# A gated attention and FFN kernel: prologue laid out token tile by token tile, filler matmuls ahead of value tile 0, value tile 4 moved

## The chip, the cores and the metric

One Trainium2 chip, eight cores, one launch. Each core works alone on its own share of the problem; nothing is sent between cores. The metric is the device time of the slowest core, in microseconds, as the median of the runs. Cores 0 to 3 are one die, cores 4 to 7 the other.

## The reference

For a batch of four sequences of 1024 tokens of width 512:

```
xn  = layernorm(x)
s   = attention(xn)          # 16 heads of 32, causal, ALiBi bias, softmax, then Wo and bo
y   = down(silu(gate(xn)) * up(xn))      # FFN 1408 wide, 4-bit packed weights with group scales
g   = silu(y / rms(y))
out = x + s * g
```

Core 2b + e computes the outputs of every second 128-token tile of sequence b, and needs keys and values of all eight tiles of that sequence.

## The kernel before, in words

Matmuls are fp16 in split form: each f32 operand is written as a high half and a low half, and a product is three fp16 matmuls (high x high, high x low, low x high). ScalarE writes each high half (`w_to_hi`, `unit_to_hi`, `first_read`), VectorE or GpSimd each low half (`w_to_lo`, `unit_to_lo`, `read`, `qk_to_lo`, `dec_to_lo`). A product of depth 512 is thus 12 matmuls of 512 columns, called a piece here.

The kernel has two stages. The **prologue** loads tokens and weights, normalises the eight token tiles, turns them with TensorE (`("x", t)`, four 128x128 f32 transposes into one of two PSUM banks `pt`), and computes the eight value tiles (`("v", t)`, `vals<-work`), the queries and keys of the first four heads (`("qk", 0..2)`) and the first four turned groups of FFN weights (`("dec", 0..3)`). Then 64 attention **steps** run, each with scores, softmax, transposes and values of one query tile of one head, and with parts of the FFN and of the other projections laid between them by a plan (`fill_plan`). The first of these parts is gate tile 0, at whose start TensorE waits for the low halves of all four groups dec 0 to 3 (`weights_ready`, lines 665 to 672).

Every engine's order is written out by hand. TensorE follows the list `PROLOGUE` (line 153) behind 11 warm-up matmuls on zeros (`WARM_UP`, line 787). ScalarE follows the same list with the weight splits set between (line 933 on), VectorE a list of its own (line 1125 on), GpSimd another (line 594 on): the powers of the variances, the normalising of two odd tiles, the bias, the diagonal scale tiles (`lay_scales`), then the low halves of qk 0, qk 1, dec 0, qk 2, dec 1, scale tiles, dec 2, scale tiles, dec 3, scale tiles. The eight pieces' results go to two PSUM banks `work` in turn: a piece waits until the piece two before it has been read. Transposes do the same with the two banks `pt` (`unit_free`, line 637).

Value tile 0 has an order of its own (L693): first the four high x high products, k by k as the high halves of the weights come, then low x high, then high x low.

All loads go through SyncE's queue in the order: tokens 0, tokens 1, identity, the four k parts of the value weights (256 KB each), tokens 2 and 3, tokens 4 and 5 (512 KB each), the query and key weights of group 0, tokens 6 and 7, then small tensors and the packed FFN weights. The same queue later gathers q and k of a head (`q<-qk_nat`, `k<-qk_nat`, eight transfers), once their halves are written; the first scores wait for them.

`token_stats(j)` on VectorE takes the statistics of the tiles of load j (one BATCH_NORM_STATS and one aggregate for each tile, then one base for the load), `token_scales(j)` on GpSimd raises it to -1/2, `normalise(t)` applies it.

Of the kernel before, what the change touches and what calls it, by code (L numbers as in the profile page):

```python
# [25 lines left out]
P = 128  # L26
# [78 lines left out]
WARM_UP = 11  # L105


def gated_attention_ffn(nc, x, wqkv, colb_t, bv, wo, bo, gu_packed, gu_scales, dn_packed, dn_scales,
                        dist_t, col_t, ident_t, out):
    S, D = x.shape  # L110
    KT = D // P
    NT = S // P
# [9 lines left out]
    X_LOADS = [(0,), (1,)] + [(t, t + 1) for t in range(2, NT, 2)]  # L122
# [24 lines left out]
    for _, _, _, ng in batches:  # L147
# [5 lines left out]
    PROLOGUE = [("x", 0), ("x", 1), ("v", 0), ("v", 1), ("x", 2), ("x", 3), ("v", 2), ("v", 3), ("x", 4), ("x", 5),  # L153
                ("qk", 0), ("x", 6), ("x", 7), ("v", 4), ("qk", 1), ("dec", 0), ("qk", 2), ("dec", 1), ("v", 5),
                ("dec", 2), ("v", 6), ("dec", 3), ("v", 7)]
# [72 lines left out]
    with ExitStack() as ctx:  # L228
# [209 lines left out]
        def _(sp):  # L438
            def load_x(j):
                a, e = X_LOADS[j][0], X_LOADS[j][-1] + 1  # L440
                sp.dma_start(x_buf[:, a:e, :], x_t[:, a:e, :]).then_inc(x_in[j], 16)
# [13 lines left out]
            load_x(2)  # L455
            load_x(3)
            load_w(0)
            load_x(4)
# [50 lines left out]
        def _(pool):  # L509
# [6 lines left out]
            def normalise(t):  # L516
                pool.wait_ge(rstd_done, load_of[t] + 1)
                nc.gpsimd.tensor_scalar(x_buf[:, t, :], x_buf[:, t, :], mv[:, t, 0:1], rstd[:, t:t + 1],
                                        ALU.subtract, ALU.mult).then_inc(xn_done[t], 1)
# [75 lines left out]
            for j, tiles in enumerate(X_LOADS):  # L595
                token_scales(j)
                if j >= 3:
                    normalise(tiles[1])
# [37 lines left out]
        def _(pe):  # L636
# [153 lines left out]
            for kind, i in PROLOGUE:  # L790
                if kind == "x":
                    pe.wait_ge(xn_done[i], 1)
                    fill_transposes(unit[kind, i], lambda k: x_buf[:, i, k * P:(k + 1) * P], KT)
                elif kind == "dec":
                    turn_weights(i)
                else:
                    piece(kind, i)
# [35 lines left out]
        def _(act):  # L833
# [99 lines left out]
            for k in range(KT - 1):  # L933
                w_to_hi("v", k)
            for kind, i in PROLOGUE:
                if kind == "x":
                    unit_to_hi(unit[kind, i], xT[:, 0, :, i * P:(i + 1) * P], KT * P, KT)
                elif kind == "dec":
                    dec_to_hi(i)
                else:  # L940
                    first_read(kind, i)
                if (kind, i) == ("x", 0):
                    w_to_hi("v", KT - 1)
                if (kind, i) == ("x", 3):
                    w_to_hi(0, 0)
                    w_to_hi(0, 1)
                elif (kind, i) in (("v", 5), ("v", 6)):
                    w_to_hi(1, i - 5)
# [26 lines left out]
        def _(dve):  # L975
# [156 lines left out]
            w_to_lo("v", 0)  # L1132
            w_to_lo("v", 1)
            prologue_lo("x", 0)
            w_to_lo("v", 2)
            w_to_lo("v", 3)
            prologue_lo("x", 1)
            token_stats(2)
            prologue_lo("v", 0)
            normalise(2)  # L1140
            normalise(3)
            prologue_lo("x", 2)
            prologue_lo("x", 3)
            token_stats(3)
            prologue_lo("v", 1)
            normalise(4)
            token_stats(4)
            prologue_lo("v", 2)
            w_to_lo(0, 0)
            w_to_lo(0, 1)  # L1150
            prologue_lo("v", 3)
            prologue_lo("x", 4)
            prologue_lo("x", 5)
            normalise(6)
            nc.vector.tensor_copy(ident16[:, :], ident[:, :]).then_inc(ident16_done, 1)
            dve.wait_ge(small_in, 32)
            nc.vector.tensor_tensor(colb[:, :], colb[:, :], col[:, 8:16], ALU.mult).then_inc(colb_done, 1)
            decode(0, 0)
            prologue_lo("x", 6)
            prologue_lo("x", 7)  # L1160
            decode(0, 1)
            prologue_lo("v", 4)
            decode(1, 0)
            decode(1, 1)
            prologue_lo("v", 5)
# [95 lines left out]
```

## Time and profile before

| | |
|---|---|
| runs | 260.82, 261.91, 300.58 us; median 261.91 |
| profiled execution | 260.92 us, slowest core 3 with a span of 259.1 us |
| spans of the eight cores | 257.5 to 259.1 us |
| TensorE busy (matmul) | 244.0 us, 94% of the span |
| VectorE, ScalarE, GpSimd busy | 196.2, 175.1, 123.5 us (76, 68, 48%) |
| share of the chain that ended last | TensorE 82%, ScalarE 5%, issue 4%, VectorE 3%, DMA 3% |

The time of the execution lies 1.8 us above its longest span. In a timeline row stand the start, the duration from first start to last end, the engine, line, operation, names and shapes, the count, and in brackets the idle time before and what ended it. In a row of a stretch stand for each engine the busy time with its count, then the granted clock of TensorE as a share of 2.4 GHz, the DMA engines' busy share and GB/s.

### The profile page before, as it was taken

The page shows a single profiled execution, that of the slowest core. Times are in us where ns is not written, and L with a number is a line of the kernel's source. Part 1 is how long each engine was busy: PE and PEld are TensorE (multiplying, and loading weights), DVE is VectorE, ACT ScalarE, POOL GpSimd, SP SyncE. Part 2 cuts the span into 40 slices and gives each one's busy share as a digit, 9 for nine tenths or more (in the row PEclk, how much of TensorE's full clock was granted, in tenths as well). Part 3 has the DMA queues.
Part 4 walks back from the last instruction along what each step waited for, and adds up shares of the span by engine and source line. Part 5 has one row for each costly group of instructions (what it writes and reads, how often), then busy time and mean ns, then how long its engine had stood idle before and what let it go on. Part 6 is the DMA issues. An engine that isn't in the chain of part 4 may idle for free.

```text
span 259.1 us, 5454 instructions; the slowest of 8 cores (257.5 to 259.1 us)
## 1 busy us (share of the span) xinstructions
PE 244.0 (94%) x1931; PEld 144.9 (56%) x1931; DVE 196.2 (76%) x430; ACT 175.1 (68%) x314; POOL 123.5 (48%) x141
## 2 busy tenths in 40 slices
PE   8498989999897999999999999999999999999993
PEld 3143544466564666656666666565666656666541
DVE  4558896677799998777878779897879668777244
ACT  3414457568978798866887887968686668678220
POOL 2013978806757366723145864656141140305782
PEclk9779999999999999999999999999999999999999
DMA  7899101220202020232011020202042110400004
GB/s 189 246 292 298 38 0 51 71 58 6 61 3 62 3 61 4 68 102 52 19 45 42 21 60 5 63 6 58 10 136 100 44 51 13 162 3 1 3 1 162
DMA packets 14763, 17.28 MB, mean 67 GB/s; under 512 B 3088, under 2 KB 9360, under 8 KB 14608
## 3 DMA queue, kind: packets, MB, share of 16 engines
q1 hardware_dynamic: 14736, 16.93, 22.7%
q8 instruction: 16, 0.26, 0.4%
q14 instruction: 11, 0.09, 0.1%
HBM read 9.58 MB, written 1.05 MB: 41 GB/s over the span
## 4 chain that ended last, share of the span: by engine, by line
PE 82%; ACT 5%; issue 4%; DVE 3%; DMA 3%; POOL 1%; SPq 1%; ACTq 0%; DVEq 0%; POOLq 0%
PE work L655 47%; PE pt L647 14%; PE ops L760 7%; PE longs L740 4%; PE pt L676 3%; DMA h_region<-in_wqkv 3%; PE work L693 2%; PE longs L774 2%; PE shorts L740 2%; ACT pt_sb L844 1%; PE work L774 1%; PE shorts L774 1%; POOL wgu_sb L532 1%; ACT wqkv_sb L837 1%; DVE pt_sb L1008 1%
## 5 line engine op out<-in xcount | busy, mean ns | idle before, releaser
L1008 DVE SCALAR_TENSOR_TENSOR pt_sb<-pt,pt_sb 128x512 f16<-128x512 f32 (+1 forms) x96 | 54.9, 598 | 26.9 <-ACT pt_sb L844 26.6
L655 PE MATMUL work<-xT,wgu_sb 128*128 128x512 f16 x264 | 64.5, 379 | 0.3 <-POOL wgu_sb L532 0.3
L844 ACT ACTIVATE pt_sb<-pt 128x512 f16<-128x512 f32 (+1 forms) x96 | 46.5, 517 | 13.5 <-PE pt L647 13.4
L868 ACT ACTIVATE scores_sb<-scores_sb,mn 128x256 f32<-128x256 f32 (+1 forms) x64 | 52.8, 825 | 2.5 <-DVE mn L1062 2.4
L647 PE MATMUL pt<-ident,scores_sb 128*128 128x128 f32 x320 | 46.1, 274 | 0.7 <-ACT x_region L881 0.4
L647 PEld LDWEIGHTS pt<-ident,scores_sb 128*128 128x128 f32 x320 | 37.3, 141 | 12.5 <-issue 3.3
L551 POOL TENSOR_TENSOR x_region<-ident,scales_in 128x512 f16<-128x512 f16 (+2 forms) x36 | 34.5, 969 | 20.4 <-DVE code_bits L1039 14.2
L655 PEld LDWEIGHTS work<-xT,wgu_sb 128*128 128x128 f16 x264 | 23.6, 98 | 21.7 <-issue 0.8
L655 PE MATMUL work<-xT,wqkv_sb 128*128 128x512 f16 x144 | 35.1, 379 | 0.6 <-issue 0.6
L1062 DVE CUSTOM_DVE_ANT_0 scores_sb<-longs,dist 128x1024 f32<-128x1024 f32 (+1 forms) x32 | 34.6, 1082 | 0.0
L655 PE MATMUL work<-wqkv_sb,h_region 128*128 128x512 f16 x132 | 31.4, 379 | 0.0
L760 PEld LDWEIGHTS ops<-vals,pt_sb 128*128 128x128 f16 x640 | 28.0, 97 | 4.5
L760 PE MATMUL ops<-vals,pt_sb 128*128 128x66 f16 x640 | 29.8, 193 | 0.0
L574 POOL TENSOR_TENSOR h_region<-th,h_region 128x512 f16<-128x512 f32 x11 | 12.7, 1158 | 34.5 <-ACT h_region L916 34.5
L655 PE MATMUL work<-wqkv_sb,xT 128*128 128x512 f16 x84 | 19.3, 380 | 1.1 <-DVE xT L1006 1.1
L655 PEld LDWEIGHTS work<-xT,wqkv_sb 128*128 128x128 f16 x144 | 13.1, 98 | 12.9 <-issue 0.8
L524 POOL TENSOR_TENSOR qk_nat<-tf,qk_nat 128x512 f16<-128x512 f32 x12 | 14.8, 1235 | 10.4 <-ACT qk_nat L863 10.4
L655 PEld LDWEIGHTS work<-wqkv_sb,h_region 128*128 128x128 f16 x132 | 12.0, 98 | 11.6
L1062 DVE CUSTOM_DVE_ANT_0 scores_sb<-shorts,dist 128x256 f32<-128x256 f32 (+1 forms) x32 | 17.6, 548 | 0.1
L740 PE MATMUL longs<-k,q 128*128 128x512 f16 x64 | 17.3, 353 | 0.0
L532 POOL TENSOR_TENSOR wgu_sb<-x_region,wgu_sb 128x512 f16<-128x512 f32 (+1 forms) x14 | 15.4, 1099 | 3.6 <-ACT wgu_sb L884 3.6
L562 POOL TENSOR_TENSOR xo<-ored,rsum 128x128 f32<-128x128 f32 x16 | 6.7, 420 | 20.0 <-DVE ored L1071 19.9
(86 smaller groups left out, 335.7 us busy)
## 6 DMA issues: line engine op xcount, KB each, us to landing
k<-qk_nat SPq DMA_DIRECT2D x64, 64.0 KB, 2.0
h_region<-in_wqkv SPq DMA_DIRECT2D x12, 256.0 KB, 7.1
q<-qk_nat SPq DMA_DIRECT2D x64, 32.0 KB, 1.9
x_region<-in_x SPq DMA_DIRECT2D x3, 512.0 KB, 9.5
x_region<-in_wo SPq DMA_DIRECT2D x1, 1024.0 KB, 5.5
x_region<-in_x SPq DMA_DIRECT2D x1, 1024.0 KB, 5.0
out<-x_region SPq DMA_DIRECT2D x4, 256.0 KB, 2.2
code_region<-in_gu_packed SPq DMA_DIRECT2D x1, 704.0 KB, 9.1
```

What stands on the lines that cost most here:

```text
L524: nc.gpsimd.tensor_tensor(qk_nat[:, buf, 1, cols], tf[:, i % 2, :], qk_nat[:, buf, 0, cols], ALU.subtract).then_inc(qk_lo, 1)
L532: nc.gpsimd.tensor_tensor(lo, staged[:, n % 2, 0:dec_width(d)], hi, ALU.subtract).then_inc(dec_lo, 1)
L551: nc.gpsimd.tensor_tensor(diag[k % 2][:, q * n * P:(q + 1) * n * P].rearrange("p (b e) -> p b e", b=n), ident16[:, :].unsqueeze(1).broadca ...
L574: nc.gpsimd.tensor_tensor(hT[i][:, 1, :], th[:, i % 2, :], hT[i][:, 0, :], ALU.subtract).then_inc(h_lo, 1)
L647: mm = nc.tensor.transpose(pt[u % 2][:, i * P:(i + 1) * P], source(i), ident[:, :])
L655: mm = nc.tensor.matmul(dst, *terms[i], start=(i == 0), stop=(i == n - 1))
L740: mm = nc.tensor.matmul(slots[s % 2][:, c:e], q4[:, h % 2, i * P:(i + 1) * P], k4[:, h % 2, c:e], start=True, stop=True)
L760: mm = nc.tensor.matmul(dst, pt_sb[:, place, c, b * P:(b + 1) * P], vals[:, t, h, :], start=(t == 0 and c == 0), stop=(t == 2 * i + 1 and ...
L844: nc.scalar.activation(dst, src, ACT.Copy, scale=scale).then_inc(unit_hi, 1)
L868: nc.scalar.activation(scores_of[n], scores_of[n], ACT.Exp, bias=mn[:, s % 4:s % 4 + 1], scale=-1.0).then_inc(exp_done, 1)
L1008: nc.vector.scalar_tensor_tensor(out=dst, in0=src, scalar=scale, in1=hi, op0=ALU.mult, op1=ALU.subtract).then_inc(unit_lo, 1)
L1062: nc.vector.tensor_tensor_reduce(scores_of[n], slots[s % 2][:, 0:WIDTH[n]], dist[:, S - WIDTH[n]:S], -SLOPES[s // QT] / QK_SCALE ** 2, 3e3 ...
```

## The change

Tokens 2 to 5 are loaded in four transfers of 256 KB instead of two of 512 KB, and have statistics and powers one by one. Fourteen more matmuls on zeros (`BRIDGE`) are issued between the transposes of token tile 1 and value tile 0. `("v", 4)` stands ahead of `("x", 6), ("x", 7)`, and `("v", 5)` directly behind them, ahead of `("qk", 1)`. On ScalarE the high halves of tokens 0 and 1 come ahead of the value weights' k 1 to 3, and the splits of the query and key weights come behind value tile 2. On VectorE the order is written anew, as shown. On GpSimd the tiles that it normalises are 5 and 7 as before.

```diff
+BRIDGE = 14
-    X_LOADS = [(0,), (1,)] + [(t, t + 1) for t in range(2, NT, 2)]
+    X_LOADS = [(t,) for t in range(6)] + [(6, 7)]
     PROLOGUE = [..., ("x", 4), ("x", 5),
-                ("qk", 0), ("x", 6), ("x", 7), ("v", 4), ("qk", 1), ("dec", 0), ("qk", 2), ("dec", 1), ("v", 5),
+                ("qk", 0), ("v", 4), ("x", 6), ("x", 7), ("v", 5), ("qk", 1), ("dec", 0), ("qk", 2), ("dec", 1),
                 ("dec", 2), ("v", 6), ("dec", 3), ("v", 7)]
...
             load_w("v")
-            load_x(2)
-            load_x(3)
+            for j in range(2, 6):
+                load_x(j)
             load_w(0)
-            load_x(4)
+            load_x(6)
...
                 token_scales(j)
-                if j >= 3:
-                    normalise(tiles[1])
+                if j >= 5:
+                    normalise(tiles[-1])
...
             for kind, i in PROLOGUE:
+                if (kind, i) == ("v", 0):
+                    for _ in range(BRIDGE):
+                        nc.tensor.matmul(longs[:, 0:512], pt_sb[:, 0, 0, 0:P], pt_sb[:, 0, 0, :], ...)
...  ScalarE
-            for k in range(KT - 1):
-                w_to_hi("v", k)
-            for kind, i in PROLOGUE:
...
-                if (kind, i) == ("x", 0):
-                    w_to_hi("v", KT - 1)
-                if (kind, i) == ("x", 3):
-                    w_to_hi(0, 0)
-                    w_to_hi(0, 1)
-                elif (kind, i) in (("v", 5), ("v", 6)):
-                    w_to_hi(1, i - 5)
+            w_to_hi("v", 0)
+            prologue_hi("x", 0)
+            prologue_hi("x", 1)
+            for k in range(1, KT):
+                w_to_hi("v", k)
+            prologue_hi("v", 0)
+            prologue_hi("x", 2)
+            prologue_hi("v", 1)
+            prologue_hi("x", 3)
+            prologue_hi("v", 2)
+            w_to_hi(0, 0)
+            w_to_hi(0, 1)
+            prologue_hi("v", 3)
+            for item in PROLOGUE[8:]:
+                prologue_hi(*item)
+                if item in (("v", 5), ("v", 6)):
+                    w_to_hi(1, item[1] - 5)
...  VectorE
             w_to_lo("v", 0)
+            prologue_lo("x", 0)
+            prologue_lo("x", 1)
             w_to_lo("v", 1)
-            prologue_lo("x", 0)
             w_to_lo("v", 2)
             w_to_lo("v", 3)
-            prologue_lo("x", 1)
             token_stats(2)
-            prologue_lo("v", 0)
+            token_stats(3)
             normalise(2)
             normalise(3)
+            prologue_lo("v", 0)
+            token_stats(4)
             prologue_lo("x", 2)
+            token_stats(5)
             prologue_lo("x", 3)
-            token_stats(3)
             prologue_lo("v", 1)
             normalise(4)
-            token_stats(4)
             prologue_lo("v", 2)
             w_to_lo(0, 0)
             w_to_lo(0, 1)
+            token_stats(6)
+            prologue_lo("x", 4)
             prologue_lo("v", 3)
-            prologue_lo("x", 4)
+            normalise(6)
             prologue_lo("x", 5)
-            normalise(6)
-            nc.vector.tensor_copy(ident16[:, :], ident[:, :]).then_inc(ident16_done, 1)
             ...  colb
+            nc.vector.tensor_copy(ident16[:, :], ident[:, :]).then_inc(ident16_done, 1)
             decode(0, 0)
+            prologue_lo("v", 4)
             prologue_lo("x", 6)
             prologue_lo("x", 7)
             decode(0, 1)
-            prologue_lo("v", 4)
+            prologue_lo("v", 5)
             decode(1, 0)
             decode(1, 1)
-            prologue_lo("v", 5)
```

## Rows read from the trace of the kernel before

**Rows 1.** The spans and granted TensorE clock of the cores, the longest and one more.
```profile
core 3: 259.1 us, clock 0.986
core 6: 258.4 us, clock 0.984
```
**Rows 2.** Busy time by stretch, core 3, from the start of gate tile 0.
```profile
49.77:259.10 209.33, 201.94 (x1737) 125.34 (x1737) 162.07 (x363) 151.73 (x274) 98.61 (x116) 1.00 0.16 47
```
**Rows 3.** Timeline, core 3, TensorE to 21 us.
```profile
1.21 4.87 PE L788 MATMUL longs<-pt_sb 128*128 128x512 f16 x11 [1.21 <-DVE pt_sb L1126]
...
6.95 0.66 PE L647 MATMUL pt<-ident,x_region 128*128 128x128 f32 x4 [0.22 <-DVE x_region L991]
11.14 5.30 PE L693 MATMUL work<-wqkv_sb,xT 128*128 128x512 f16 x12 [3.54 <-ACT xT L844]
...
18.92 1.04 PE L647 MATMUL pt<-ident,x_region 128*128 128x128 f32 x8
```
**Rows 4.** Busy time by stretch with the granted clock, core 3.
```profile
6.10:9.50 3.40, 1.28 (x8) 0.81 (x8) 1.15 (x2) 0.43 (x1) 0.21 (x1) 1.00 0.81 158
...
11.10:16.25 5.15, 5.11 (x13) 1.81 (x14) 4.07 (x9) 1.11 (x2) 0.70 (x1) 0.50 0.94 290
```
**Rows 5.** Timeline, core 3, ScalarE.
```profile
11.29 0.63 ACT L837 ACTIVATE wqkv_sb<-h_region 128x512 f16<-128x512 f32 x1 [0.21 <-DMA h_region<-in_wqkv]
...
19.61 1.08 ACT L844 ACTIVATE xT<-pt 128x512 f16<-128x512 f32 x2
```
**Rows 6.** Timeline, core 3, VectorE.
```profile
4.36 0.68 DVE L980 BATCH_NORM_STATS2 stats<-x_region 128x6 f32<-128x512 f32 x1
...
5.37 0.54 DVE L991 TENSOR_SCALAR x_region<-x_region,mv,rstd 128x512 f32<-128x512 f32 x1
...
9.73 0.69 DVE L997 SCALAR_TENSOR_TENSOR wqkv_sb<-h_region,wqkv_sb 128x512 f16<-128x512 f32 x1 [2.24 <-ACT wqkv_sb L837]
...
20.23 1.29 DVE L1006 TENSOR_TENSOR xT<-pt,xT 128x512 f16<-128x512 f32 x2 [1.51 <-ACT xT L844]
```
**Rows 7.** DMA, core 3: load of tokens 2, 3; size, us to landing.
```profile
x_region<-in_x SPq DMA_DIRECT2D x1, 512.0 KB, 8.8
```
**Rows 8.** Timeline, core 3, TensorE from value tile 2 to gate tile 0.
```profile
21.07 0.38 PE L655 MATMUL work<-wqkv_sb,xT 128*128 128x512 f16 x1 [1.12 <-DVE xT L1006]
...
28.00 2.75 PE L655 MATMUL work<-xT,wqkv_sb 128*128 128x512 f16 x12 [0.58 <-issue]
...
37.51 0.38 PE L676 MATMUL pt<-x_region,code_bits 128*128 128x128 f16 x4 [0.70 <-issue]
...
48.76 0.27 PE L740 MATMUL shorts<-k,q 128*128 128x256 f16 x1
...
49.77 0.59 PE L655 MATMUL work<-xT,wgu_sb 128*128 128x512 f16 x2 [0.31 <-POOL wgu_sb L532]
```
**Rows 9.** Timeline, core 3, GpSimd: low halves of qk 2 and of dec 3.
```profile
42.02 1.16 POOL L524 TENSOR_TENSOR qk_nat<-tf,qk_nat 128x512 f16<-128x512 f32 x1 [1.00 <-ACT qk_nat L863]
...
48.47 1.15 POOL L532 TENSOR_TENSOR wgu_sb<-x_region,wgu_sb 128x512 f16<-128x512 f32 x1 [0.59 <-ACT wgu_sb L884]
```
**Rows 10.** Timeline, core 3, SyncE's queue: tokens 2 to 5, gather of k.
```profile
3.99 1.84 SPq L441 DMA_DIRECT2D x_region<-in_x  x2
...
42.45 2.43 SPq L496 DMA_DIRECT2D k<-qk_nat  x4
```
**Rows 11.** Timeline, core 6, TensorE: tokens 0 and 1, value tile 0, gate tile 0.
```profile
6.89 0.63 PE L647 MATMUL pt<-ident,x_region 128*128 128x128 f32 x4 [1.47 <-DVE x_region L991]
7.79 0.92 PE L647 MATMUL pt<-ident,x_region 128*128 128x128 f32 x4 [0.27 <-DVE x_region L991]
11.26 4.53 PE L693 MATMUL work<-wqkv_sb,xT 128*128 128x512 f16 x12 [2.54 <-ACT xT L844]
...
49.06 1.24 PE L655 MATMUL work<-xT,wgu_sb 128*128 128x512 f16 x5 [0.31 <-POOL wgu_sb L532]
```
**Rows 12.** Busy time by stretch, core 6: while tile 1 is turned.
```profile
8.25:8.75 0.50, 0.47 (x3) 0.07 (x1) 0.09 (x1) 0.00 (x0) 0.00 (x0) 0.50 0.87 152
```

More of the change, by code:

```diff
@@ L790, in _ @@
             for kind, i in PROLOGUE:
+                if (kind, i) == ("v", 0):
+                    for _ in range(BRIDGE):
+                        nc.tensor.matmul(longs[:, 0:512], pt_sb[:, 0, 0, 0:P], pt_sb[:, 0, 0, :], start=True, stop=True)
                 if kind == "x":
@@ L932, in _, with prologue_hi @@
             nc.scalar.activation(mn[:, 0:1], neghalf[:, 0:1], ACT.Exp).then_inc(table_loaded, 1)
-            for k in range(KT - 1):
-                w_to_hi("v", k)
-            for kind, i in PROLOGUE:
+            def prologue_hi(kind, i):
                 if kind == "x":
```

## The prediction, made before the changed kernel was run

> **What bounds the kernel now.** I read the cores' spans first, then the busy times by stretch, then the timelines of TensorE, ScalarE, VectorE and GpSimd up to gate tile 0.
>
> From the start of gate tile 0 to the end core 3 takes 209.3 us, at full clock, with TensorE busy for 201.9 [rows 2]. Core 6 starts gate tile 0 at 49.06 and has a span of 258.4 [rows 1, 11]: again 209.3. So behind that point all cores run the same course, nothing there is touched by the change, and the only number to forecast is when each core starts gate tile 0. Every microsecond of it counts in full, and the slowest core decides.
>
> Ahead of it, core 3 has three losses. Tiles 0 and 1 are turned by 7.6, then TensorE sits idle for 3.54 us until value tile 0 starts at 11.14 [rows 3]. The granted clock was 1.00 up to 9.5, fell in that idle time, and value tile 0's twelve matmuls ran at 0.50, which is 1.2 GHz [rows 4]: 5.1 us to the next piece, where twelve at full clock take 2.59 (2.75 from first start to last end, less one latency of 0.38, is 2.37 for eleven, 0.216 each) [rows 8]. Then 1.12 us are lost ahead of value tile 2, 0.58 ahead of qk 0, 0.70 ahead of dec 0, and 0.31 ahead of gate tile 0 [rows 8].
>
> **Part 1: ScalarE's order and the filler.** Tile 0's high half no longer stands behind the weights' k 1 and 2, so value tile 0 is ready up to k 2 by about 10.6. Its last high x high product still needs k 3, whose transfer is not moved: high half from 11.29 to 11.92 [rows 5]. The 14 fillers start when tile 1 is turned, at 7.6. At full clock they take 14 x 0.216 = 3.0 us, to 10.6, and nobody waits for them. If they hold the clock, the nine matmuls from k 3 on end at 11.95 + 9 x 0.216 = 13.9 and value tile 1 at 16.5. Before, value tile 1 ended and tile 2's transposes started at 18.92 [rows 3]. So the gain is 2.4 us here. One end of the range is the filler at half clock throughout, 14 x 0.427 = 6.0 us (0.427 from the warm-up, ten gaps in 4.87 less a latency of 0.6 [rows 3]); that is rival C.
>
> **Part 2: statistics one by one.** Two tiles' load landed 8.8 us after issue, at 12.8 [rows 7, 10]; half of it can be no later, so tile 2 costs VectorE at most 0.2 us of waiting behind the weights' last low half at 12.6. Two more transfers cost SyncE about 0.9 us of issue by the 1.84 for two [rows 10]; the weights of group 0 behind them are split 5 us after they used to be issued and landed, so this is hidden. On VectorE one tile costs 1.01 us from statistics to base (4.36 to 5.37), normalising 0.54, a low half 0.69 [rows 6]. Run in the new order: statistics 2 and 3 to 14.65, normalise 2, 3 with the powers on GpSimd to 16.1, value tile 0's low half to 16.8, statistics 4 to 17.8, tile 2's low half to 18.5. Tile 2's high half starts 0.7 us after the transposes and takes half of 1.08 [rows 3, 5]: 16.5 + 1.2 = 17.7. So VectorE now ends last, by 0.8 us, and value tile 2 starts at 18.6 instead of 21.07: 2.5 us gained. Statistics 4 stand in that path; if VectorE is late, this is what is late next. Value tile 3 then waits for value tile 1's low half, due at 20.9, while value tile 2 runs to 21.2: covered by 0.3 us.
>
> **Part 3: from value tile 2 to the end of qk 2.** In the new order TensorE has seven pieces (values 2, 3, qk 0, values 4, 5, qk 1, 2) of 2.59, twice eight transposes at 0.87, and dec 0 at 0.2: 20.1 us. The wait for the splits of group 0 (0.58) goes, as VectorE has them at 23.9 against 24.7. Value tile 4 needs value tile 3's low half, by my list at 26.8 against 27.3. The wait of dec 0 for the scale tiles (0.70) goes, as value tile 5 now fills it: tile 7's low half and the decode end near 33.7, GpSimd's last scale tile near 35.8, dec 0 is due at 35.9. So qk 2 ends at 38.7 instead of 40.5. Only 1.8 of the 2.5 us show there, because one piece more stands ahead of it.
>
> **Part 4: from qk 2 to gate tile 0.** What is left for TensorE is dec 1, 2, 3 and two value tiles, 5.8 us, to 44.5. Two things come in beside. The scores need k and q: the gather of q follows qk 1's low half (near 38.6), eight issues take 2.5 + 2.4 us [rows 10], landing near 45.0, so the scores lose about 0.5. And gate tile 0 needs dec 3's low half. GpSimd started qk 2's low half 1.5 us after qk 2 ended and then has in order four low halves at 1.16 and two scale tiles at 1.04 (the low halves from [rows 9], 1.04 from the pair that GpSimd lays in 2.08): 1.5 + 6.7 + 0.14 = 8.4 us, gate tile 0 at 47.1. Before, 9.3 us lay between the two, with GpSimd idle for 0.59 ahead of the last of them [rows 9]; now it is GpSimd, not TensorE, that ends last, and 2.1 us of TensorE's lead are lost there.
>
> **Sum for core 3.** To value tile 2 the change gains 2.5 us (parts 1 and 2), from there to the end of qk 2 it loses 0.7 (20.1 instead of 19.4: one piece more, two waits less), and in the tail it gains 0.9 (8.4 instead of 9.3). 49.77 - 2.7 = 47.1. Bounds: 1.5 (every VectorE cover in parts 2 and 3 fails by half a microsecond) to 4.0 (GpSimd's chain is 1.3 us shorter). Span 256.4.
>
> **The slowest core.** Core 6 is not like core 3. Its transposes came 1.47 us after the warm-up, and its clock fell to 0.50 while tile 1 was being turned, at or before 8.25, not in the long idle time behind [rows 11, 12]. The filler starts at 8.7 and can't undo that. It begins at half clock and has to bring it back. Before, the clock came back within value tile 0, whose twelve took 4.5 us. I take half of the fillers at half clock: 7 x 0.427 + 7 x 0.216 = 4.5 us, to 13.2; the ends are none (11.7) and all (14.7). Value tiles 0 and 1 add 5.2, then 2.15 to value tile 2 (as from 18.92 to 21.07 [rows 3, 8]), then 28.5 as in core 3: gate tile 0 at 49.05, as before. So core 6 gains nothing, and becomes the slowest with 258.3. What a core does there hangs on how long the tokens took to land and when the clock was granted, so it is not always core 6; with eight cores I expect one like it in most runs.
>
> The Trainium skill (TensorE: Matmul & The Clock Gate, Part 4: PE-mode transpose) says that transposes don't count as TensorE's activity as matmuls do. Core 6's clock, falling while it transposed, agrees; core 3's, which stayed at 1.00 through its own, doesn't show it. By that rule alone more cores than one would start the filler at half clock, which is rival C's case; it raises C by a few points.
>
> Span 258.3 plus the 1.8 us outside it (260.92 - 259.1) is 260.1 us against 260.92 in the profiled execution, and 1.8 under the median of 261.91, which lies 1.0 above that execution.
>
> **Rivals.**
> - B, all cores hold the clock. Then cores 3 and 6 look alike, the span is 256.4 to 257.0, the time 258.2 to 258.8. For it: the other cores, read in the same way, had 1.00 until tile 1 was turned, as core 3 had [rows 4]. Against it: core 6.
> - C, slower: the slowest core runs the filler at half clock and starts value tile 0 late. With all 14 at half clock core 6 has gate tile 0 at 50.6, span 259.8, time 261.6; if value tile 0 is at half clock as well, 2.5 more, 264.1. It decides once 11 of the 14 are at half clock (8.7 + 11 x 0.427 + 3 x 0.216 = 14.0, gate tile 0 at 49.9, where core 3 was). Against it: 4.9 us of warm-up had been enough to have the clock up for the transposes [rows 3, 4].
> - D, the gain drowns in the tail: VectorE's new order makes value tile 4 or dec 0 wait, or GpSimd's low halves slip, by 2 us in all cores. Time 260.9, no change. For it: three covers of only 0.1 to 0.5 us in part 3.
>
> **How the numbers follow.** Forecast 0.42 (259.6 to 260.7), B 0.25, D 0.16, C 0.13, something not listed 0.04. The median may lie up to 1 us above a profiled execution, as it did. The range 258.3 to 262.1 holds the forecast, D, most of B and the nearer end of C. Two per cent, about what can be told from no change, is 5.2 us; no case reaches 256.7, and 267.2 needs a fault that I don't see. Faster by more 0.03, within 0.94, slower by more 0.03.
>
> **What the changed profile would show.** Part 1 is right if value tile 0 takes under 3.4 us at 1.00 in most cores and ends near 13.9. Part 2 if value tile 2 waits for tile 2's low half and starts near 18.6. Part 3 if neither qk 0 nor dec 0 waits. Part 4 if gate tile 0 waits over 1 us for GpSimd's dec 3, with TensorE idle near 45. The forecast for the slowest core is right if the core with the longest span is one with fillers 0.43 us apart, and wrong if all cores start gate tile 0 within 1 us of each other.

## The result, and the profile after

The changed kernel takes 261.18 us, median of 12 runs (260.86 to 261.65), against 261.75 us for the kernel before in the same comparison: a ratio of 0.9981, 95% interval 0.9973 to 0.9990. So it is faster by half a microsecond, which is real and within 2% of nothing. The forecast was 260.1 us, 1.8 under the median shown before it. The time lies in the range (258.3 to 262.1) but the gain is a third of what was forecast. Executions in which cores of a die ran at a mean clock of 0.9 or less are left out here and below, and those cores where single cores are counted.

The profiled execution took 261.16 us, 1.8 more than the span of its slowest core. First the cores: span, and mean granted clock of TensorE, for five of the eight (cores 1, 4 and 7 took 257.0, 257.0 and 256.9).

```profile
core 0: 257.2 us, clock 0.997
core 2: 259.3 us, clock 0.993
core 3: 258.8 us, clock 0.993
core 5: 258.9 us, clock 0.993
core 6: 259.4 us, clock 0.991
```

There are two kinds: cores at 256.9 to 257.2 us with the clock at 0.996 or more, and cores at 258.8 to 259.4 with 0.991 to 0.993. Before, all cores were of one kind behind gate tile 0 (209.2 to 209.4 us from its start to the end). The page of the slowest, core 6, shows where it lost: the clock is down in slices 8 and 9 (45.4 to 58.4 us), behind the start of gate tile 0 at 48.52.

```profile
PEclk9999999889999999999999999999999999999998
```

The timeline of TensorE on core 0, a core that kept the clock (start, duration, engine, line, operation, shapes, count; in brackets the idle time ahead of the group and what ended it):

```profile
8.20 3.19 PE L794 MATMUL longs<-pt_sb 128*128 128x512 f16 x14
11.22 2.75 PE L694 MATMUL work<-wqkv_sb,xT 128*128 128x512 f16 x12
13.81 2.75 PE L656 MATMUL work<-wqkv_sb,xT 128*128 128x512 f16 x12
...
18.51 5.34 PE L656 MATMUL work<-wqkv_sb,xT 128*128 128x512 f16 x24 [1.07 <-DVE xT L1019]
...
36.29 0.38 PE L677 MATMUL pt<-x_region,code_bits 128*128 128x128 f16 x4 [0.33 <-issue]
...
45.21 0.28 PE L741 MATMUL shorts<-k,q 128*128 128x256 f16 x1
...
48.12 1.89 PE L656 MATMUL work<-xT,wgu_sb 128*128 128x512 f16 x8 [2.19 <-POOL wgu_sb L533]
```

The first three rows answer [rows 3]. The fillers run at 0.216 us each, value tile 0 starts right behind them and its twelve matmuls take 2.75 us instead of the 5.30 of core 3 before, and value tile 2 starts at 18.51, where core 3 had 21.07 [rows 8] and core 0 itself 20.10. The last two rows show the price: the scores (45.21) are followed by 2.19 us without work until GpSimd delivers the low half of dec 3. From value tile 2 to gate tile 0 it is 29.61 us, and 28.70 before (49.77 - 21.07 [rows 8]). I read the same 29.60 to 29.62 in every core of this execution.

Behind gate tile 0 core 0 needs 257.2 - 48.12 = 209.1 us, close to the 209.3 of before [rows 2]. Core 5 needs 210.8. Its timeline, and then its busy time by stretch (length, then TensorE's matmuls and weight loads, VectorE, ScalarE and GpSimd, each with its count, then granted clock, DMA share and GB/s):

```profile
45.13 0.28 PE L741 MATMUL shorts<-k,q 128*128 128x256 f16 x1
48.09 3.46 PE L656 MATMUL work<-xT,wgu_sb 128*128 128x512 f16 x8 [2.25 <-POOL wgu_sb L533]
```

```profile
45.10:48.05 2.95, 0.71 (x3) 0.21 (x3) 2.17 (x5) 1.22 (x4) 2.95 (x4) 1.00 0.24 62
48.25:51.25 3.00, 3.00 (x8) 1.06 (x7) 0.00 (x0) 0.86 (x1) 1.69 (x2) 0.50 0.21 52
51.75:60.00 8.25, 8.25 (x71) 5.30 (x70) 6.47 (x16) 5.29 (x10) 1.04 (x1) 1.00 0.19 49
```

In the 2.95 us ahead of gate tile 0, TensorE works for 0.71 us. The clock is still at 1.00 there, and then 0.50 (1.2 GHz) for the first 3.0 us of gate tile 0, whose eight matmuls take 3.46 us instead of 1.89. It costs 210.8 - 209.1 = 1.7 us. Cores 3, 5 and 6 pay it (210.8 to 210.9); core 0, with the same idle time, doesn't. The clock doesn't fall at the same moment in each. In core 6 the first matmuls of gate tile 0 still run at full clock, and it is at half from about 50 to 53 us:

```profile
48.52 2.39 PE L656 MATMUL work<-xT,wgu_sb 128*128 128x512 f16 x8 [2.20 <-POOL wgu_sb L533]
```

It is the same kind of loss as the one that the filler takes away at value tile 0 [rows 3, 4], at a place where there was none before.

Core 2 is the third kind, the one the forecast was made of:

```profile
7.31 0.63 PE L648 MATMUL pt<-ident,x_region 128*128 128x128 f32 x4 [1.90 <-DVE x_region L1004]
8.21 1.12 PE L648 MATMUL pt<-ident,x_region 128*128 128x128 f32 x4 [0.27 <-DVE x_region L1004]
9.12 4.33 PE L794 MATMUL longs<-pt_sb 128*128 128x512 f16 x14
13.28 2.75 PE L694 MATMUL work<-wqkv_sb,xT 128*128 128x512 f16 x12
...
50.18 1.89 PE L656 MATMUL work<-xT,wgu_sb 128*128 128x512 f16 x8 [2.19 <-POOL wgu_sb L533]
```

Its clock fell while tile 1 was turned, 1.90 us after the warm-up, and the fillers had to bring it back. Its gate tile 0 starts 2.1 us later than core 0's, and there it keeps the clock.

Why GpSimd is late can be read from its own timeline, here of core 0, with the two rows of VectorE that lie beside it:

```profile
40.81 1.37 POOL L525 TENSOR_TENSOR qk_nat<-tf,qk_nat 128x512 f16<-128x512 f32 x1 [0.98 <-ACT qk_nat L867]
42.14 1.16 POOL L533 TENSOR_TENSOR wgu_sb<-x_region,wgu_sb 128x512 f16<-128x512 f32 x1
43.26 1.03 POOL L552 TENSOR_TENSOR x_region<-ident,scales_in 128x512 f16<-128x512 f16 x1
44.25 1.60 POOL L533 TENSOR_TENSOR wgu_sb<-x_region,wgu_sb 128x512 f16<-128x512 f32 x1
...
46.82 1.15 POOL L533 TENSOR_TENSOR wgu_sb<-x_region,wgu_sb 128x512 f16<-128x512 f32 x1
```

```profile
40.48 0.68 DVE L1010 SCALAR_TENSOR_TENSOR wqkv_sb<-h_region,wqkv_sb 128x512 f16<-128x512 f32 x1
44.17 0.68 DVE L1010 SCALAR_TENSOR_TENSOR wqkv_sb<-h_region,wqkv_sb 128x512 f16<-128x512 f32 x1
```

From 40.81 on GpSimd has no idle time until dec 3's low half ends at 47.97. Two of its operations are longer than before, 1.37 for 1.16 and 1.60 for 1.23, and each has a split of VectorE beside it (40.48 to 41.16 and 44.17 to 44.85), which reads two tensors from SBUF. The 0.58 us are half of what the way from value tile 2 to gate tile 0, called the tail below, lost against the forecast (29.6 us, where 28.5 was forecast). The Trainium skill (GPSIMD Engine Reference, section 1. Specifications) says that GpSimd's SBUF interfaces are shared with VectorE, with contention when a VectorE instruction has two SBUF inputs. These rows agree, and so does the run with the values at their old places, where the same two operations take 1.15 and 1.23 (below). In the rows of this case the one that began second is the longer one: here VectorE's splits began first and kept their 0.68 us. In the kernel before, GpSimd began first, with a scale tile, and it was the split that took 1.30. Core 3 before:

```profile
44.28 1.04 POOL L551 TENSOR_TENSOR x_region<-ident,scales_in 128x512 f16<-128x512 f16 x1
44.57 1.30 DVE L997 SCALAR_TENSOR_TENSOR wqkv_sb<-h_region,wqkv_sb 128x512 f16<-128x512 f32 x1
```

### The profile page after: what moved, and what is told of

Its sections match the earlier page's. It is cut to its first block, busy times and chain, and to the rows that moved or that the text cites. A ratio compares the mean times of both kernels' runs of the same rounds, so it can differ in the third digit from the quotient of the medians.

```text
span 259.4 us, 5488 instructions; the slowest of 8 cores (256.9 to 259.4 us)
## 1 busy us (share of the span) xinstructions
PE 245.8 (95%) x1945; PEld 146.3 (56%) x1945; DVE 196.7 (76%) x432; ACT 175.3 (68%) x314; POOL 123.8 (48%) x143
## 4 chain that ended last, share of the span: by engine, by line
PE 82%; ACT 5%; issue 3%; DVE 3%; DMA 3%; POOL 2%; SPq 1%; POOLq 0%; ACTq 0%; DVEq 0%
PE work L656 47%; PE pt L648 14%; PE ops L761 7%; PE longs L741 4%; DMA h_region<-in_wqkv 3%; PE pt L677 3%; PE longs L775 2%; PE shorts L741 2%; POOL wgu_sb L533 1%; ACT wqkv_sb L841 1%; ACT pt_sb L848 1%; PE work L775 1%; PE shorts L775 1%; ACT tf L860 1%; PE work L694 1%
## 5 line engine op out<-in xcount | busy, mean ns | idle before, releaser
L656 PE MATMUL work<-xT,wgu_sb 128*128 128x512 f16 x264 | 65.4, 383 | 2.2 <-POOL wgu_sb L533 2.2
L761 PE MATMUL ops<-vals,pt_sb 128*128 128x66 f16 x640 | 29.8, 193 | 0.0
```

The lines of the kernel that those rows point to most:

```text
L656: mm = nc.tensor.matmul(dst, *terms[i], start=(i == 0), stop=(i == n - 1))
L761: mm = nc.tensor.matmul(dst, pt_sb[:, place, c, b * P:(b + 1) * P], vals[:, t, h, :], start=(t == 0 and c == 0), stop=(t == 2 * i + 1 and ...
```

## The experiments

Three questions were open: whether the 1.7 us at gate tile 0 are the clock and nothing else; whether the tail's extra time comes from GpSimd's order, from the moved value tiles, or from both; and which part of the change earned what was earned. The main rival to the clock theory was that the cores lose the time later, in contention behind gate tile 0; the rival to GpSimd's order was that TensorE is short of k, q or value tiles there. Four kernels ran together on one chip, four on a second, four on a third, each time beside the kernel before. "Span less gate" is a core's span less the start of its gate tile 0.

### Ten dummy matmuls ahead of gate tile 0

```diff
+                        for _ in range(10 if (kind, i) == ("gate", 0) else 0):
+                            nc.tensor.matmul(bank[:, :], pt_sb[:, 0, 0, 0:P], pt_sb[:, 0, 0, :], start=True, stop=True)
```

> The changed kernel with ten more matmuls on zeros in the 2.2 us that TensorE waits ahead of gate tile 0 (written to gate 0's own bank, overwritten after). Theory T1: the wait of 3.0 us between value tile 7 and gate tile 0 costs some cores the full clock, and this takes 1.7 us from them. Then no core has a granted clock under 1.00 between 47 and 53 us, gate tile 0 keeps its start (48.1 in a core whose tokens came early), and only cores whose clock fell at the tokens stay above 258.5; time 260.2 to 260.9. Rival T2: the clock at gate 0 is a by-product and the cores lose as much somewhere else; time 261.2, spans up to 259.5 as before, with clock losses later.

Ratio to before 0.9972 (0.9956 to 0.9989), median 261.45 us: no gain over the changed kernel. The clock did what it should: over all runs 94 of 102 cores have a mean of 0.996 or more, against about half of them in the changed kernel, and span less gate is 209.1 to 209.3 us in all eight cores of the profiled execution. But the mean core is at 258.57 us. Core 3's TensorE tells why:

```profile
45.64 0.28 PE L743 MATMUL shorts<-k,q 128*128 128x256 f16 x1 [0.79 <-DMA k<-qk_nat]
...
46.19 2.32 PE L717 MATMUL work<-pt_sb 128*128 128x512 f16 x10
48.34 1.89 PE L656 MATMUL work<-xT,wgu_sb 128*128 128x512 f16 x8
```

The scores wait 0.79 us for k, so the fillers start late, and at 2.3 us for ten they are longer than the hole: they end 0.6 us after dec 3's low half (47.7). From value tile 2 to gate tile 0 it is 29.9 to 30.6 us. The run missed its expectation (260.2 to 260.9): what the clock gave back behind gate tile 0 was lost again ahead of it, so its time alone can't say what the clock is worth.

### Five of them

```diff
-                        for _ in range(10 if (kind, i) == ("gate", 0) else 0):
+                        for _ in range(5 if (kind, i) == ("gate", 0) else 0):
```

> The changed kernel with five fillers ahead of gate tile 0 instead of ten, which end 1 us before dec 3's low half is there. T1 (the wait costs the clock there): nearly no core with a clock under 0.996 but those that lost it at the tokens, mean span of a core 0.6 to 0.8 us under that of the changed kernel beside it, slowest core nearly the same where one lost it at the tokens: time 260.3 to 261.0. T2 (a by-product): mean span unchanged. If the gather of k stalls by 1 us as it did with ten fillers, the stall goes with the place of the code, not with the fillers' length.

Ratio 0.9916 (0.9889 to 0.9942), median 260.06 us (259.70 to 260.82); the changed kernel, beside it, 261.73. Core 5:

```profile
45.38 0.28 PE L743 MATMUL shorts<-k,q 128*128 128x256 f16 x1 [0.81 <-DMA k<-qk_nat]
...
45.93 1.24 PE L717 MATMUL work<-pt_sb 128*128 128x512 f16 x5
47.59 1.89 PE L656 MATMUL work<-xT,wgu_sb 128*128 128x512 f16 x8 [0.41 <-POOL wgu_sb L533]
```

Five end before GpSimd does (0.41 us of waiting are left), and from value tile 2 to gate tile 0 it is 29.6 us in seven of the eight cores, as in the changed kernel (29.8 in core 1, whose k came 1.57 us late). So here only the clock differs. Over all runs 39 of 40 cores have 0.996 or more, span less gate is 209.1 to 209.3 in all eight cores of the profiled execution, and the mean core is 257.74 us against 258.47. This settles the first question: nothing in contention, all in the clock, 1.7 us in each core that loses it. The time is a little under the expected 260.3 to 261.0: with one core of 40 under 0.996, hardly one can have lost the clock at the tokens.

### The changed kernel again, beside that run

No edit.

> The changed kernel itself, run beside the three that follow so that cores of the same chip are compared. T1: about half of its cores lose the clock once, at the tokens or at gate tile 0; mean span of a core near 258.2 to 258.6, time 261.2 to 261.6.

Ratio 0.9981 (0.9965 to 0.9997), median 261.73 us. In the profiled execution six of eight cores lose the clock at gate tile 0, with span less gate 210.6 to 210.9, where it was three the first time; the other two lost it while tile 1 was turned. Over all runs of it 44 of 78 cores kept 0.996 or more (mean 257.74 us) and 34 didn't (mean 259.42). The mean of the slowest core is 259.88, so in nearly every execution some core of the eight pays.

### GpSimd's order

```diff
             dec_to_lo(1)
-            lay_scales(1, 0)
             dec_to_lo(2)
-            lay_scales(1, 1)
             dec_to_lo(3)
+            lay_scales(1, 0)
+            lay_scales(1, 1)
             lay_scales(1, 2)
```

> The changed kernel with GpSimd's low halves of dec 2 and dec 3 ahead of the two scale tiles of batch 1. T1: GpSimd's chain ended last ahead of gate tile 0, so gate tile 0 starts 1.5 us earlier (46.5 instead of 48.1), TensorE's idle time there falls from 3.0 to 1.4 us and the clock holds; spans 255.8 without and 257.5 with a clock loss at the tokens, time 259 to 259.7. Rival T3: the time is given back at once, because the scale tiles come later and the turn of weights in step 2 waits for them, or because the scores' softmax ends last; gate tile 0 early, time 260.8 to 261.2.

Ratio 0.9887 (0.9862 to 0.9912), from three runs: 258.58, 259.48, 260.01 us. GpSimd and the first row of TensorE at gate tile 0, core 0:

```profile
42.15 2.27 POOL L533 TENSOR_TENSOR wgu_sb<-x_region,wgu_sb 128x512 f16<-128x512 f32 x2
45.26 1.16 POOL L533 TENSOR_TENSOR wgu_sb<-x_region,wgu_sb 128x512 f16<-128x512 f32 x1 [0.84 <-ACT wgu_sb L888]
46.37 4.03 POOL L552 TENSOR_TENSOR x_region<-ident,scales_in 128x512 f16<-128x512 f16 x4
```

```profile
46.56 1.89 PE L656 MATMUL work<-xT,wgu_sb 128*128 128x512 f16 x8 [0.63 <-DVE vals L1091]
```

The two scale tiles aren't needed for gate tile 0. With them behind the low halves GpSimd even waits for dec 3 (0.84), gate tile 0 starts 28.05 us after value tile 2 instead of 29.61, and no core loses the clock there. The mean core is at 256.6 us, where the changed kernel has 258.2 to 258.5.

The rival was that the time is given back behind gate tile 0. A part is: span less gate is 209.2 to 209.8 us instead of 209.1. It isn't the scale tiles that take it. Six of the eight cores wait there for the k of the next head, and the two that don't have 209.2 and 209.3:

```profile
51.41 0.28 PE L741 MATMUL shorts<-k,q 128*128 128x256 f16 x1 [0.47 <-DMA k<-qk_nat]
```

The last experiment has the same order on GpSimd, no such wait, and 209.0 to 209.2. Why k comes late there is open (last section).

The same kernel ran once more on the third chip, as the partner of the last two runs:

> The changed kernel with GpSimd's low halves of dec 2 and 3 ahead of the scale tiles, once more beside the next. T1: gate tile 0 28.05 us after value tile 2, mean span of a core 256.5, time 259.0 to 259.8.

One run, 259.38 us; 28.05 us from value tile 2 to gate tile 0 again, and the cores at 256.6 us in the mean. The two cores of the profiled execution that stood out, 1 and 3, have fillers of 4.15 and 3.98 us: there the clock fell while the tokens were turned, a loss that GpSimd's order doesn't touch.

### GpSimd's order in the kernel before

```diff
             dec_to_lo(1)
-            lay_scales(1, 0)
             dec_to_lo(2)
-            lay_scales(1, 1)
             dec_to_lo(3)
+            lay_scales(1, 0)
+            lay_scales(1, 1)
```

> The kernel before with GpSimd's new order alone (low halves of dec 2 and 3 ahead of the scale tiles). T1: there GpSimd waits 0.59 us for ScalarE's high half of dec 3, so its order is free; gate tile 0 stays 28.7 us behind value tile 2, time as before within 0.3 us (262.0). Rival T8: the order is worth 1.5 us in any kernel; 260.6.

One run: 262.79 us, against a median of 262.12 for the kernel before. From value tile 2 to gate tile 0 it takes 28.69 to 28.71 us, unchanged in all eight cores; that, more than the single time, shows it. So the order was worth nothing in the kernel before, where GpSimd waited 0.59 us for dec 3 anyway [rows 9]; the change made it worth 1.6 us.

### Value tiles 4 and 5 at their old places

```diff
-                ("qk", 0), ("v", 4), ("x", 6), ("x", 7), ("v", 5), ("qk", 1), ("dec", 0), ("qk", 2), ("dec", 1),
+                ("qk", 0), ("x", 6), ("x", 7), ("v", 4), ("qk", 1), ("dec", 0), ("qk", 2), ("dec", 1), ("v", 5),
```

(and VectorE's low halves of the two with them; all the rest is the changed kernel's)

> The changed kernel with value tiles 4 and 5 at their old places in all three orders (x 6, x 7, v 4, qk 1, dec 0, qk 2, dec 1, v 5); the rest of the new layout and the fillers stay. T5: the piece more ahead of qk 2 is what GpSimd's chain can't make up. Then dec 0 waits for the scale tiles by about 1.3 us, qk 2 ends near 37.5 instead of 39.3, gate tile 0 starts 29.6 - 1.2 = 28.4 us after value tile 2 (46.9), TensorE's idle time there is under 1 us and no core loses the clock; time 259.3 to 260.2. Rival T6: GpSimd's own work from the first scale tile on is the bound whatever the order of values; gate tile 0 at 48 as before, time 261.2.

Ratio 0.9914 (0.9881 to 0.9948), median 260.14 us (259.34 to 260.65), mean core 257.30. Core 0, first TensorE and then GpSimd:

```profile
36.02 0.38 PE L677 MATMUL pt<-x_region,code_bits 128*128 128x128 f16 x4 [1.01 <-issue]
...
47.27 0.27 PE L741 MATMUL shorts<-k,q 128*128 128x256 f16 x1
...
48.29 1.89 PE L656 MATMUL work<-xT,wgu_sb 128*128 128x512 f16 x8 [0.31 <-POOL wgu_sb L533]
```

```profile
40.54 1.15 POOL L525 TENSOR_TENSOR qk_nat<-tf,qk_nat 128x512 f16<-128x512 f32 x1 [0.99 <-ACT qk_nat L867]
...
44.18 1.23 POOL L533 TENSOR_TENSOR wgu_sb<-x_region,wgu_sb 128x512 f16<-128x512 f32 x1 [0.33 <-ACT wgu_sb L888]
```

The 3 us between the last value tile and gate tile 0 are gone, TensorE waits for GpSimd by 0.31 us as it did before, and all eight cores keep the clock there. The tail is 29.1 us, though 28.4 had been expected: dec 0 now waits 1.01 us (0.70 before), and tile 7's transposes wait 0.4 us for GpSimd's normalising. So the move of the two value tiles cost the changed kernel 0.5 us of tail and the clock in nearly half its cores; it did save those waits, but they were worth less.

### The kernel before with the filler alone

```diff
+BRIDGE = 14
...
+                if (kind, i) == ("v", 0):
+                    for _ in range(BRIDGE):
+                        nc.tensor.matmul(longs[:, 0:512], pt_sb[:, 0, 0, 0:P], pt_sb[:, 0, 0, :], start=True, stop=True)
```

> The kernel before with the 14 fillers alone. T1: value tile 0 still starts near 11.1 (its high half is late) but at full clock, ends near 14, value tile 2 starts near 18.7, and the tail stays as before (dec 3 not held by GpSimd, TensorE idle for under 1 us ahead of gate tile 0, no clock loss there): gate tile 0 near 47.5, spans 256.8 to 258.5, time 259.5 to 260.3, faster than the changed kernel. Rival T4: without the new orders VectorE holds value tile 2 where it was; value tile 2 after 20.5, time 261.5.

> The kernel before with the 14 fillers alone, once more, since it had one undisturbed run only. T1: it gives what the whole change was to give: v 0 at full clock, 28.7 us from value tile 2 to gate tile 0, TensorE idle for 0.3 us ahead of it, no clock loss there. Mean span of a core 257.5, slowest 258.5 to 259.0, time 260.2 to 260.6, against 261.2 to 261.7 for the whole change. T4 (the new orders are what gains): 261.7 or more.

It ran on two chips, and one whole run of 260.22 us is left to compare, too few for a ratio. Single cores can be read. In the two profiled executions they take 257.2 and 257.3 us, and 257.1, 257.4, 257.9 and 256.9. Over all runs the mean core is at 257.6 us on the first chip (38 cores) and 257.4 on the second (24), where the kernel before has 259.4 and 259.1. Core 2 of the first:

```profile
11.47 2.76 PE L694 MATMUL work<-wqkv_sb,xT 128*128 128x512 f16 x12 [0.65 <-ACT xT L848]
...
19.13 5.48 PE L656 MATMUL work<-wqkv_sb,xT 128*128 128x512 f16 x24 [1.05 <-DVE xT L1010]
...
47.83 1.89 PE L656 MATMUL work<-xT,wgu_sb 128*128 128x512 f16 x8 [0.31 <-POOL wgu_sb L533]
```

Value tile 0 at full clock, the tail 28.70 us as ever, no clock lost at gate tile 0. So the filler alone gains 1.7 to 1.8 us in the mean core, and the whole change 0.9 (259.4 to 258.5): the rest of the change takes back half of what the filler gives. Beside its moved value tiles it has a part that gains, as the changed kernel with the values at their old places is at 257.3, 2.1 under the kernel before. That the whole execution with the filler alone is faster than the changed kernel is likely, but one run doesn't show it.

### The changed kernel without the filler

```diff
-BRIDGE = 14
+BRIDGE = 0
```

> The changed kernel without the 14 fillers. T1 (part 1 of the prediction was right): the clock falls in the idle time, value tile 0 runs at half clock behind the weights' k 3 (nine at 0.427 instead of 0.216, 1.9 us), value tile 2 starts near 20.5 instead of 18.6, gate tile 0 near 50, and the time is 262.0 to 262.8, above the kernel before. Rival T4: the fillers are not what gains, the order of ScalarE and VectorE is; then value tile 2 starts by 19.2 and the time is 261.2.

Ratio 1.0066 (1.0041 to 1.0091), runs of 263.8 to 264.5 us, above the expected 262.0 to 262.8. Value tile 0, core 0:

```profile
10.83 4.66 PE L694 MATMUL work<-wqkv_sb,xT 128*128 128x512 f16 x10 [0.70 <-ACT wqkv_sb L841]
```

Its last ten matmuls are at half clock. This core pays twice, at value tile 0 and again at gate tile 0, whose eight matmuls take 2.89 us; its span less gate is 210.9. That second loss was not in the expectation. So without the filler the new layout is a loss of 1.7 us on the kernel before, and the filler is worth 2.2 us to it (263.5 by the ratio on 261.75, against 261.25).

### Tokens 2 to 5 in pairs again

```diff
-    X_LOADS = [(t,) for t in range(6)] + [(6, 7)]
+    X_LOADS = [(0,), (1,)] + [(t, t + 1) for t in range(2, NT, 2)]
```

(with the statistics, of a pair each, at the places of tiles 2 and 4)

> The changed kernel with tokens 2 to 5 loaded and measured in pairs again (two transfers of 512 KB, two sets of statistics). The prediction's part 2: statistics of the pair 4, 5 now stand whole ahead of tile 2's low half, 1.7 instead of 1.0 us, so value tile 2 starts 0.6 us later (19.1 for 18.5) and gate tile 0 with it; mean span of a core 0.6 us above the changed kernel's, time 261.7. Rival: the statistics have slack, no difference within 0.2 us.

Ratio 0.9997 (0.9980 to 1.0015), median 262.30 us (261.7 was expected), mean core 259.27 us, 0.8 more than the changed kernel beside it. From value tile 1 to value tile 2 it takes 5.1 to 5.6 us instead of 4.7. VectorE, core 1:

```profile
13.13 1.28 DVE L993 BATCH_NORM_STATS2 stats<-x_region 128x6 f32<-128x512 f32 x2 [0.73 <-DMA x_region<-in_x]
...
15.65 1.00 DVE L1004 TENSOR_SCALAR x_region<-x_region,mv,rstd 128x512 f32<-128x512 f32 x2 [0.81 <-POOL rstd L514]
```

A pair's load lands together and the statistics wait for it, 0.73 us; then normalising waits 0.81 for GpSimd's powers, with no statistics of another tile to fill the time. One by one, both waits are gone. Loading one by one is worth 0.4 to 0.9 us ahead of value tile 2, and 0.8 us in the mean core (0.6 was expected).

### GpSimd's order and a longer warm-up

```diff
-WARM_UP = 11
-BRIDGE = 14
+WARM_UP = 14
+BRIDGE = 12
```

(and GpSimd's order as above)

> The same with 14 warm-up matmuls instead of 11 and 12 fillers instead of 14. T1: a core loses the clock at the tokens because they land over 1.3 us after its warm-up ends; a warm-up that ends at 6.3 to 7.3 leaves no such gap, so no core runs its fillers at half clock (none over 2.8 us for 12), and the slowest core is within 1 us of the mean: slowest span 257.2, time 258.8 to 259.1. Rival T7: the longer warm-up holds back the tokens' transposes in cores whose clock is still at half, by up to 1 us; value tile 0 then starts late, mean span up by 0.3 us or more, time 259.5.

Ratio 0.9853 (0.9832 to 0.9874), from two runs, 258.24 and 258.25 us, under the expected 258.8 to 259.1: the fastest version of the study. Two of its cores, and the fillers on core 0:

```profile
core 2: 255.6 us, clock 1.000
core 3: 256.5 us, clock 1.000
```

```profile
8.34 2.75 PE L794 MATMUL longs<-pt_sb 128*128 128x512 f16 x12
```

The twelve fillers take 2.75 us in all eight cores, all mean clocks are 0.998 or more, and the spans lie between 255.6 and 256.5 us. That the longer warm-up is what holds the clock through the transposes fits this and fits the fillers of 4.0 and 4.2 us of its partner, but with two runs of one and one of the other it is not more than likely.

Two things in it are not the clock. The mean core is 0.5 us faster than its partner's, and in the profiled executions 0.3 of that lies behind gate tile 0, where the late k of the next head is gone. And the length of the gap between warm-up and tokens, which the expectation goes by, doesn't decide it: core 3 of the partner lost the clock with 0.74 us between the two, while core 5 of the changed kernel kept it with 1.72.

## Why the prediction was right and wrong

**Part 1 held.** Value tile 0 ran at full clock in all eight cores, and value tile 1 followed it at 13.4 to 14.2 in seven of them (forecast 13.9). The filler did what it was costed to do.

**Part 2 held.** Value tile 2 waits for tile 2's low half on VectorE and starts at 18.1 to 18.9 in the seven cores that held the clock (forecast 18.6). The run with pairs shows the mechanism.

**Part 3 held but for its last cover.** qk 0 doesn't wait. dec 0 still waits, 0.33 us in its row and 0.50 in the cadence of 2.59 us a piece, and starts at 36.29 where 35.9 had been expected. From value tile 2 to the end of qk 2 it is 20.75 us instead of 20.1. Beside the 0.50 of dec 0, 0.16 is a slip in the sum: it counts seven pieces at 2.59, from start to start, but the value of before beside it (19.4) runs to the end of the last piece, which is 2.75 behind its start.

**Part 4 was right in what ends last and mis-sized.** Gate tile 0 does wait for GpSimd's dec 3 with TensorE idle, 2.2 us. But the 8.4 us from qk 2 measured 8.9: four low halves were taken at 1.16, from rows with no split of VectorE beside them [rows 9], and two of the four took 1.37 and 1.60. Together with part 3 the tail is 29.6 us, where 28.5 was forecast and 28.7 was the value before. In a core of the kind that the forecast for the slowest was about, this is the whole miss: core 2 has value tile 0 at 13.28 (forecast 13.2) and value tile 2 at 20.57 (20.55), then 29.61 instead of 28.5, so gate tile 0 at 50.18 instead of 49.05, and 259.3 us instead of 258.3.

**The step that failed is a sentence at the top:** "behind that point all cores run the same course". Part 4 itself forecast TensorE idle from 44.5 to 47.1, and costed it as that idle time alone. It was 3.0 us with 0.7 us of work in it, of the size of the hole ahead of value tile 0 that the whole first part is about (3.54 us in core 3, 2.54 in core 6 [rows 3, 11]), and it took the clock in three cores (six in the repeat), 1.7 us each. A core like those was forecast at 256.4 us. Core 6: 0.3 us later at value tile 2, 1.1 in the tail, 1.6 of clock make its 259.4. The five dummy matmuls show that step alone: 1.7 us faster in the median, and only the clock is changed.

With that loss taken away the median is 260.06 us, and 260.1 was forecast. The agreement is luck. The tail there is still 1.1 us longer than forecast in every core, and the core that the forecast put into most executions, one that lost the clock at the tokens, is rare, as far as the mean clock shows: one of 40 is under 0.996. The two errors cancel, and the slowest core has 258.4 us in the mean of those runs, where 258.3 was forecast. In the profiled execution the tail weighs as much as the clock at gate tile 0: core 2 lost nothing there and is still only 0.1 us under the slowest, core 6.

**The forecast gain of 1.8 us** holds 1.0 us that no step gives. The steps gain 0.8 us on the profiled execution (260.92 to 260.1); the rest is the distance of that execution from the median of three runs. Measured, the profiled execution after takes 261.16, 0.2 more than the one before, and the median is 0.6 lower.

**The mean and the slowest.** The mean core gains 0.9 us or a little more (before 259.4, after 258.5 beside each other). The gain of the whole is smaller, because each execution draws eight times for two losses, the one ahead of the filler and the one at gate tile 0. With about half of the cores losing one of them, an execution in which none does hardly occurs. Before, the loss at value tile 0 was taken by all eight cores of the profiled execution (0.984 to 0.992 in mean clock) and by nearly all in the other runs, so that the mean and the slowest lay closer (259.4 and 260.4). The mean clock is a rough sign, though: 15 of 348 cores of the kernel before have 0.996 or more and are no faster (259.8 us), and no trace of one is kept.

**The rivals.** B (all hold) is refuted by core 2 and the cores that lose the clock at gate tile 0. C's mechanism is there, in one core of eight the first time and two the second, but the fillers did bring the clock back, and value tile 0 starts 4.2 to 4.5 us after the first of them, where 4.5 was taken. D named the low halves on GpSimd, and its time (260.9) is the nearest of all; but it had them slip by 2 us in all cores, and the tail grew by 0.9 against the kernel before. The rest was the clock, of which it had no word either.

## What to carry to other kernels

When a change hands the last place on the path from one engine to another, look at the whole length of the idle time that TensorE then gets: if the trace shows anywhere that the clock fell over such a stretch, cost the new one at the same price, and fill it. Put work that the next step doesn't need behind work that it does on the queue of the engine that ends last (worth nothing in the kernel before, 1.6 us after the change). On several cores count how many draws there are: a loss that hits half of the cores is paid in full by the time.

## What the hardware showed that I had not expected

- The same idle time costs the clock in some cores and not in others: 3.0 us ahead of gate tile 0, with 0.7 us of work in it, three cores of eight in one execution and six in another. Nor does it fall at once: core 6 still began gate tile 0 at full clock. What decides it isn't settled by these runs.
- GpSimd's f32 difference to f16 (128x512) took 1.15 to 1.25 us, and 1.37 and 1.60 where a split of VectorE, with two SBUF inputs, had begun before it. Where GpSimd had begun first, the split took 1.30 instead of 0.68.
- One issue of the gathers takes SyncE up to 1.5 us longer than the others, and the place moves with the program. With dummy matmuls ahead of gate tile 0 it hits the k of head 0, whose four issues usually take 2.4 to 2.5 us, in all eight cores of both runs. With GpSimd's other order it hits the k of head 1 in all eight the first time, but in the repeat two of the cores have it at head 2 instead. In the last experiment all eight have it at head 2. SyncE, core 0 of the first and core 1 of the second:

```profile
41.95 3.47 SPq L497 DMA_DIRECT2D k<-qk_nat  x4
```

```profile
46.84 3.53 SPq L497 DMA_DIRECT2D k<-qk_nat  x4
```

  It makes the scores wait 0.3 to 1.6 us. With five dummy matmuls that was hidden in all cores but one; with ten it delayed gate tile 0, and at head 1 it cost about half a microsecond behind gate tile 0. Its cause wasn't tested.
